# A Mamba mixer's input term built from scaled copies and transposes alone, with loads, columns and gates' products reordered

### Which function is being tuned?

```python
mod = _silu(c) @ wmod                      # shifts, scales, gates: 6 x 256
h = layernorm(x) * (1 + ca) + sa
h, gate = split(h @ in_proj_w.T)           # 512 each
h = silu(causal_conv4(h) + conv_b)
dt, B, C = split(h @ x_proj_w.T)           # 128, 16, 16
dt = softplus(dt @ dt_proj_w.T + dt_proj_b)
dA = exp(dt[..., None] * A)
dBu = (dt * h)[..., None] * B[:, :, None, :]
s = s * dA_t + dBu_t                       # scan over 1024 tokens, per width and state
y = sum_n(s * C) + h * D
x = x + ga * ((y * silu(gate)) @ out_proj_w.T)
```

### What was edited?

- dt*h*B from the third step on: all four chunks of a tile are transposes of ScalarE's scaled copies (`sw` has 4 chunks instead of 2). The first two steps use diagonals for all four chunks, the first by VectorE, the second by GpSimd. ScalarE no longer builds diagonals.
- The late half's dt*h is copied out of PSUM by VectorE instead of ScalarE.
- Loads: layer 0's first columns come on SyncE's queue behind the first half of x, and the second half of x behind the projection's weights. TensorE computes those columns ahead of the first transposes.
- The late half of the first layernorm is normalised by GpSimd, transposed in the middle of x_proj, and modulated later.
- The gates' products, their copy and their clamping go from before the scans to tile 16 and after.
- The late gate's silus go from tile 110 to behind the last tile, and the last step is multiplied by C block by block.

```diff
-ON_DVE = 0, 0, 2
+ON_DVE = 2, 0, 2
-BLOCK_A, BLOCK_B, BLOCK_C = 13, 35, 110
+BLOCK_A, BLOCK_B = 13, 37
+LATE_IN = 1, 2, 3, 4
+EARLY_GATE = 8, 10, 12, 13
+GATES = 16
+LATE_X = 21
-LATE_DT = 24, 26, 28, 30
+LATE_DT = 27, 29, 31, 33
-LATE_U = 48, 50, 52, 54
-LATE_GATE = 62, 65, 68, 71
+LATE_U = 50, 52, 54, 56
+LATE_GATE = 66, 69, 72, 75
...
-            db = sbt(during, "db", [P, DRING, HC, P])
-            sw = sbt(during, "sw", [P, 2, HC - DIAGS, E])
+            sw = sbt(during, "sw", [P, 2, HC, E])
+            db = sw[:, 1, 0:2, :].rearrange("p n (c t) -> p n c t", c=HC)
...
             load(ident[:], "ident", "ld_ident")
-            sp.dma_start(x[:, HC:TC, :], xv[:, HC:TC, :]).then_inc(s["ld_x1"], 16)
+            load(wcol0[:], "wcol0", "ld_mod0")
             load(small0[:], "small0", "ld_small")
             sp.dma_start(win[:, :, 0:E], d["win"][:, :, 0:E]).then_inc(s["ld_win"], 16)
+            sp.dma_start(x[:, HC:TC, :], xv[:, HC:TC, :]).then_inc(s["ld_x1"], 16)
...
-            keep_warm(30, 0)
+            keep_warm(20, 0)
+            pe.wait_ge(s["c_silu"], 1)
+            pe.wait_ge(s["ld_mod0"], 16)
+            mod_columns(7, [wcol0[:, k, :] for k in range(KC)], 0, 2, 0, 0).then_inc(s["mod_mm"], 1)
             pe.wait_ge(s["ld_ident"], 16)
             ln_transpose(0, 0, 0)
-            pe.wait_ge(s["ld_mod0"], 16)
-            pe.wait_ge(s["c_silu"], 1)
-            mod_columns(7, [wcol0[:, k, :] for k in range(KC)], 0, 2, 0, 0).then_inc(s["mod_mm"], 1)
-            ln_transpose(0, 0, 1)
...
-            mod_gates(0, wgate0, 1).then_inc(s["mod_mm"], 1)
             pe.wait_ge(s["ld_mix"], 32)
             for j in range(EC):
                 pe.wait_ge(s["hc_ready"], j + 1)
...
+                if j == 0:
+                    ln_transpose(0, 0, 1)
...
                 for c in range(HC):
                     dst = ps[:, 4 + i % 3, c * P:(c + 1) * P]
-                    if c < DIAGS or k == 0:
-                        last = mm(dst, uT[:, th * HC + c, j * P:(j + 1) * P], db[:, k % DRING, c, :], start=True, stop=True)
+                    if k < 2:
+                        last = mm(dst, uT[:, c, j * P:(j + 1) * P], db[:, k, c, :], start=True, stop=True)
                     else:
-                        last = nc.tensor.transpose(dst, sw[:, k % 2, c - DIAGS, j * P:(j + 1) * P], ident[:])
+                        last = nc.tensor.transpose(dst, sw[:, k % 2, c, j * P:(j + 1) * P], ident[:])
...
+                if i == GATES:
+                    pe.wait_ge(s["ld_mod"], 32)
+                    pe.wait_ge(s["constants_set"], 5)
+                    mod_gates(0, wgate0, 7).then_inc(s["mod_mm"], 1)
...
+            act.dma_start(alog[:], d["alog"]).then_inc(s["ld_alog"], 16)
             act.dma_start(cs[:], d["c"]).then_inc(s["ld_c"], 16)
-            act.dma_start(alog[:], d["alog"]).then_inc(s["ld_alog"], 16)
-            act.dma_start(wcol0[:], d["wcol0"]).then_inc(s["ld_mod0"], 16)
-            act.wait_ge(s["ld_c"], 16)
-            A(scs[:], cs[:], ACT.Silu).then_inc(s["c_silu"], 1)
             nc.scalar.preload_act_table_set("exp_and_others")
             act.wait_ge(s["ld_alog"], 16)
             then(A(alog[:], alog[:], ACT.Exp))
             then(nc.scalar.mul(aneg[:], alog[:], -1.0))
+            nc.scalar.preload_act_table_set("silu_and_others")
+            act.wait_ge(s["ld_c"], 16)
+            A(scs[:], cs[:], ACT.Silu).then_inc(s["c_silu"], 1)
             nc.scalar.preload_act_table_set("sqrt_and_others")
...
             for i in range(TILES):
                 decay(i)
                 k, j = i // EC, i % EC
-                if j == 2 and DRING <= k + 2 < STEPS:
-                    spread_b(k + 2)
+                if i - 2 in LATE_IN:
+                    last_tap(1, LATE_IN.index(i - 2))
                 if j == 3 and k + 2 < STEPS:
-                    times_b(k + 2, 2)
-                if j == 0 and 2 <= k + 1 < STEPS:
-                    times_b(k + 1, 3)
-                if i in (1, 2):
-                    times_b(1, i + 1)
-                if 5 <= i < 5 + EC:
-                    last_tap(1, i - 5)
+                    times_b(k + 2, 0)
+                if j < 3 and 2 <= k + 1 < STEPS:
+                    times_b(k + 1, j + 1)
...
-                if i == BLOCK_C:
-                    nc.scalar.preload_act_table_set("silu_and_others")
-                    act.wait_ge(s["dt_raw"], EC + HC)
-                    for c in range(HC, TC):
-                        A(gate[:, c, :], gate[:, c, :], ACT.Silu).then_inc(s["gate_silu"], 1)
-                    nc.scalar.preload_act_table_set("exp_and_others")
-
+
+            nc.scalar.preload_act_table_set("silu_and_others")
+            act.wait_ge(s["dt_raw"], EC + HC)
+            for c in range(HC, TC):
+                A(gate[:, c, :], gate[:, c, :], ACT.Silu).then_inc(s["gate_silu"], 1)
             nc.scalar.preload_act_table_set("sqrt_and_others")
...
+            def last_times_c(k):
+                pool.wait_ge(s[f"c_row{k % RING}"], 16 * (k // RING + 1))
+                for j in range(EC):
+                    pool.wait_ge(s["scan_done"], EC * k + j + 1)
+                    states = st_ring[:, k % RING, j, :]
+                    tt(states, states, cbc[:, k % RING, :], ALU.mult).then_inc(s["cmul_done"], 1)
```

More of the change, by code:

```diff
@@ L22 @@
 RING = 4
-DRING = 3
 NH = T // HT
@@ L140, in adaln_two_layers @@
         uT = sbt(mixer, "uT", [P, TC, E])
-        u = sbt(mixer, "u", [P, EC, HT])
+        u = sbt(mixer, "u", [P, 2, HT])
         wcol2 = [a[:, HC:HC + 3, :].rearrange("p c e -> p (c e)") for a in (uT, gate)]
+        wgate0 = [a[:, TC - 1, :] for a in (uT, gate)]
         c_sb = xn[0:NS, 0:HC, :].rearrange("p c d -> p (c d)")
@@ L147, in adaln_two_layers @@
         sign0 = xn[:, HC + 2:TC, :]
+        u_late = [u[:, 0, :], u[:, 1, :], sign0.rearrange("p c d -> p (c d)"), dtr]
         with ExitStack() as before:
             wcol0 = sbt(before, "wcol0", [P, KC, 2 * D])
-            wgate0 = sbt(before, "wgate0", [P, KC, 2 * D])
         with ExitStack() as during:
@@ L302, in adaln_two_layers @@
             "pool_step": "Pool",
-            "constants_set": "Pool: 4 ones, zeros, epsilons; 5 conditioning spread over columns",
+            "constants_set": "Pool: 4 ones, zeros, epsilons; 5 conditioning spread over columns; 9 late chunks of the first layernorm",
             "c_silu": "Act: silu of the conditioning",
@@ L317, in adaln_two_layers @@
             "ln_sd": "Act: a half's standard deviations",
-            "ln_scale": "DVE: the early half's factors and offsets",
+            "ln_scale": "DVE: a half's factors and offsets: first layernorm early, late, then the others' early halves",
             "ln_first": "DVE: an early chunk that DVE normalised",
             "ln_early": "Act: an early chunk that Act normalised",
-            "ln_norm": "DVE: a late chunk normalised",
+            "ln_norm": "DVE: a late chunk normalised, second and third layernorm",
             "ln_T": "PE: a half transposed",
@@ L338, in adaln_two_layers @@
             "dt_ready": "Act: softplus of a block of a half",
-            "skip_ready": "Pool: the skip weights as diagonal matrices, then B of the second and third step",
+            "skip_ready": "Pool: the skip weights as diagonal matrices, then B of the second step",
             "u_ready": "dt * h of a block of a half: early half by DVE, late half by Pool",
             "u_T": "PE: that transposed; then a chunk of y",
-            "uT_sb": "the same in SBUF: early half by DVE, late half by Act",
-            "db_ready": "a step's B on diagonals: the first by DVE, from the fourth by Act",
-            "sw_ready": "Act: a step's u times B, of the later chunks",
+            "uT_sb": "DVE: the same in SBUF",
+            "db_ready": "DVE: the first step's B on diagonals",
+            "sw_ready": "Act: a step's u times B, from the third step on",
             "dbu_mm": "PE: dt * h * B of a block in PSUM",
@@ L349, in adaln_two_layers @@
             "carry_ready": "Pool: a step's last states of the early half",
-            "cmul_done": "Pool: a step's states times C",
+            "cmul_done": "Pool: a step's states times C; of the last step each block",
             "sum_done": "PE: a block of them added up in PSUM",
@@ L544, in mod_gates @@
                 for k in range(KC):
-                    last = mm(ps[:, b, :], scb[:, l, k, :], w[:, k, :], start=k == 0, stop=k == KC - 1)
+                    last = mm(ps[:, b, :], scb[:, l, k, :], w[k], start=k == 0, stop=k == KC - 1)
                 return last
             def ln_transpose(n, base, th):
-                if th:
-                    pe.wait_ge(s["ln_norm"], HC * (n + 1))
+                if th and n == 0:
+                    pe.wait_ge(s["constants_set"], 5 + HC)
+                elif th:
+                    pe.wait_ge(s["ln_norm"], HC * n)
                 else:
@@ L555, in ln_transpose @@
```

(127 more changed lines are left out.)

44 lines of the change are left out of this document (21 added, 23 removed).

### What did one profiled run look like?

The page is one execution under the profiler, slowest core; times in us unless marked ns, Lnnn a source line. Parts: engine busy times, 40 slices in busy tenths (PEclk is TensorE's granted clock), DMA queues, the critical chain, the costliest instruction groups (busy, mean ns, idle before and its releaser), DMA issues.

```text
span 407.2 us, 6335 instructions; the slowest of 8 cores (399.0 to 407.2 us)
## 1 busy us (share of the span) xinstructions
PE 364.5 (90%) x2465; PEld 298.1 (73%) x2465; DVE 269.3 (66%) x422; ACT 232.7 (57%) x410; POOL 187.0 (46%) x98
## 2 busy tenths in 40 slices
PE   8799897998889999999999996979598989969885
PEld 3646654876788989779999996978585744639674
DVE  1465879566638277878897877962357657871665
ACT  4365676956789168867697879823214461223420
POOL 1108109975669457958588666960000002050042
PEclk9689999999999589999999998989899998989999
DMA  6940300101000101111131101000799000000000
GB/s 176 297 166 0 108 2 26 52 27 53 27 27 26 53 21 36 54 46 33 48 131 53 53 30 44 7 2 0 217 318 392 23 2 0 1 0 2 2 2 13
DMA packets 11340, 26.14 MB, mean 64 GB/s; under 512 B 2576, under 2 KB 4240, under 8 KB 10544
## 3 DMA queue, kind: packets, MB, share of 16 engines
q1 hardware_dynamic: 10880, 25.19, 19.1%
q10 hardware_dynamic: 432, 0.56, 0.5%
HBM read 25.55 MB, written 0.20 MB: 63 GB/s over the span
## 4 chain that ended last, share of the span: by engine, by line
PE 67%; ACT 14%; DVE 13%; issue 3%; DMA 2%; POOL 1%; POOLq 0%; ACTq 0%; DVEq 0%
PE ps L691 11%; PE ps L669 11%; PE ps L671 5%; DVE st_ring L1704 4%; PE ps L706 3%; PE ps L857 3%; ACT sw L1235 3%; ACT dA_ring L1215 3%; PE ps L538 3%; PE ps L558 2%; PE ps L581 2%; PE ps L574 2%; PE ps L615 2%; PE ps L1000 2%; DMA alog<-in_alog_dram 2%
## 5 line engine op out<-in xcount | busy, mean ns | idle before, releaser
L1514 POOL TENSOR_TENSOR st_ring<-st_ring,cbc 128x2048 f32<-128x2048 f32 x32 | 145.5, 4547 | 25.4 <-DVE st_ring L1704 23.9
L1704 DVE TENSOR_TENSOR_SCAN st_ring<-dA_ring,ps 128x512 f32<-128x512 f32 x64 | 75.5, 1211 | 38.0 <-PE ps L671 24.3
L669 PE MATMUL ps<-db,uT 128*128 128x128 f32 x528 | 83.0, 283 | 8.5 <-DVE st_ring L1704 8.5
L1704 DVE TENSOR_TENSOR_SCAN st_ring<-dA_ring,carry,ps 128x512 f32<-128x512 f32 x64 | 77.5, 1264 | 16.1 <-ACT dA_ring L1215 8.3
L1215 ACT ACTIVATE dA_ring<-dt_,aneg 128x512 f32<-128x512 f32 x128 | 87.7, 709 | 0.0
L669 PEld LDWEIGHTS ps<-db,uT 128*128 128x128 f32 x528 | 71.5, 197 | 15.2 <-DVE st_ring L1704 11.4
L691 PE MATMUL ps<-ident,st_ring 128*128 128x128 f32 x512 | 77.9, 283 | 2.4 <-POOL st_ring L1514 2.4
L1235 ACT ACTIVATE sw<-uT,bct 128x512 f32<-128x512 f32 x62 | 44.2, 713 | 54.1 <-PE ps L671 50.9
L691 PEld LDWEIGHTS ps<-ident,st_ring 128*128 128x128 f32 x512 | 63.5, 148 | 9.4 <-issue 6.1
L671 PE MATMUL ps<-ident,sw 128*128 128x128 f32 x248 | 48.6, 279 | 0.0
L671 PEld LDWEIGHTS ps<-ident,sw 128*128 128x128 f32 x248 | 32.3, 146 | 0.0
(11 more groups left out here) (326 smaller groups left out, 539.2 us busy)
## 6 DMA issues: line engine op xcount, KB each, us to landing
cbc<-c_rows SPq DMA_DIRECT2D x32, 256.0 KB, 3.2
w<-in_w_dram SPq DMA_DIRECT2D x3, 1600.0 KB, 22.0
x<-in_x_dram SPq DMA_DIRECT2D x2, 512.0 KB, 9.1
wmix<-in_win_dram SPq DMA_DIRECT2D x2, 512.0 KB, 11.9
wgate<-in_wgate_dram SPq DMA_DIRECT2D x2, 512.0 KB, 8.4
wg<-in_wg_dram SPq DMA_DIRECT2D x1, 1024.0 KB, 8.3
wu<-in_wu_dram SPq DMA_DIRECT2D x1, 1024.0 KB, 11.1
wd<-in_wd_dram SPq DMA_DIRECT2D x1, 1024.0 KB, 13.9
```

The costliest lines, as they stand in the source:

```text
L669: last = mm(dst, uT[:, th * HC + c, j * P:(j + 1) * P], db[:, k % DRING, c, :], start=True, stop=True)
L1514: tt(states, states, over(cbc[:, k % RING, :].unsqueeze(1), [P, EC, HT]), ALU.mult).then_inc(s["cmul_done"], 1)
L1704: V.tensor_tensor_scan(st_ring[:, r, j, :], dA_ring[:, i % (2 * EC), :], ps[:, 4 + i % 3, :], first, ALU.mult, ALU.add).then_inc(s["scan_d ...
```

### How fast was the old version?

| | us |
|---|---|
| median of 3 runs | 408.85 (406.77 to 409.61) |
| profiled execution | 408.7 |
| its span, slowest core (3); all cores | 407.2; 399.0 to 407.2 |
| busy: TensorE, weight loads, VectorE, ScalarE, GpSimd | 364.5, 298.1, 269.3, 232.7, 187.0 |
| 128 scans of VectorE | 75.5 + 77.5 |
| mean granted TensorE clock of core 3 | 0.947 |

### Did it help?

The kernel now needs 2.5% less time.

| | before | after |
|---|---|---|
| median | 408.18 us (406.77 to 409.61) | 398.07 us (397.37 to 407.30) |
| ratio of the times, 95% interval | 1 | 0.9746 (0.9694 to 0.9798) |
| profiled execution; span of its slowest core | 408.7; 407.2 (core 3) | 397.4; 395.5 (core 5) |
| busy: TensorE, VectorE, ScalarE, GpSimd | 364.5, 269.3, 232.7, 187.0 | 343.5, 268.7, 246.5, 192.2 |
| mean granted clock of that core | 0.947 | 0.937 |

Faster by 2.5%, some 10 us, where 25 were forecast. The run of 407.30 us fell in a second, slower state, in which the cores of one die show a lower clock, and the ratio leaves such runs out. The table divides the span of the slowest core by its scans, which run in the order of the tiles 0 to 127 on VectorE; each entry is the time from one scan's start to another's, and the last column is the time at half clock (1.2 GHz) among tiles 40 to 64.

The account below looks back on a forecast made before the run. The scan stage, 221 us and limited by TensorE, was taken to bound the kernel. 22 us from it, 3 ahead and 2 at the end took 408.9 to 382, set at 384 us for ScalarE's lost slack, between 372 and 397.

Parts of the forecast that it names:

- TensorE bounds the stage and that 25 us of its work go: Scan stage: TensorE, busy about 206 of 221 us, rarely waits; transposes and smaller shifts leave it about 182 us.
- the scan stage falls from 221 us to 199: First scan to the multiplication by C after the last: 221 us before, 199 forecast, 22 less.
- a sum of busy times, 182 us: Scan stage: TensorE's remaining work, about 182 us, below which the stage can't go.
- an allowance for waits "no cheaper" than before: Scan stage: waits between the engines cost 15 us of 221 before and get no cheaper; 199 us taken.
- ScalarE and TensorE then balance, with the scans close behind: Scan stage: ScalarE about 181 us, TensorE about 182; scans and GpSimd (4.5 us a step) close behind.
- 3 us come from ahead of the scans: Before the first scan: earlier input projection and gates' products (1.72 us) off the path save 3 us.
- The reason for holding back: Ahead of the scans: ScalarE's roots come later behind one more table load, so only 3 us were taken.
- splitting the last multiplication leaves a quarter of it, 2 us in all: Kernel's end: about a quarter of 4.52 us stays behind the last scan; table load and silus return some; 2 us.
- ScalarE's balance: Scan stage: 41 us more scaled copies, less 19.8 for diagonals and some 6 for late silus and evictions: about 181 us.
- The slower side, starved TensorE at half clock: Scan stage: ScalarE starves TensorE, clock falls to 0.5 over some 40 us or more; about 415 us; slower 0.03.

### Why was the prediction wrong in size?

The prediction was 384 us (372 to 397) and the kernel took 398.1, after 408.2: faster, as forecast, but by 10 us and not by 25. (A tile is one of the 128 scans, 128 x 512 each, with its input term and its sums.) Half clock below is 1.2 GHz, the lower of the two clocks of TensorE. The main cause of the miss is a new mutual wait of TensorE and VectorE in tiles 50 to 58, over four copies that VectorE makes behind its scans: with these copies moved ahead of the scans, and nothing else changed, the kernel took 391.3 us (ratio 0.9515 instead of 0.9746, some 9 us). The main cause of the gain is the input term by transposes: with two chunks of a tile built by diagonals again and all else kept, the kernel took 409.7 us (ratio 0.9975), so it is worth some 9 us. The ratios are to the kernel before on the same chip.

- **That TensorE bounds the stage and that 25 us of its work go.** Right in the main. Its busy time fell by 21 us (364.5 to 343.5) although its clock was lower, and at the end of the stage the chain of waits afterwards runs over ScalarE's copies and exponentials at 0.61 us each where TensorE stood before. TensorE did not leave the chain, though: between tiles 80 and 108 it holds 59% of it, after 94%.
- **That the scan stage falls from 221 us to 199.** This is the step that failed; it fell by 4 us (first scan to end of last: 220.9 to 217.2). It was worked out as a sum of busy times, 182 us, and an allowance for waits "no cheaper" than before. The allowance held no new wait, and the sum no new time at half clock: in the stage TensorE was busy 192.3 us and not 182, and stood idle 24.9 us where it had stood idle 14.6 before. The diff held the new wait: the late half's dt*h is copied out of PSUM by VectorE two tiles behind its transpose and behind that tile's scan, and TensorE asks for the copy at that very tile. Three waits of 2.0 to 2.5 us of TensorE, each followed by one of 1.7 to 3.0 us of VectorE, and a second spell at half clock behind them made tiles 40 to 64 9.0 us longer. With the copies on ScalarE the stretch took 45.2 us instead of 52.8, with the copies on VectorE ahead of the scan 41.7, and the scans together 206.2 us. Of the 18 us missing in the stage this is 11; with it gone the stage still took 7 us more than forecast, which is the next point. The Trainium skill (TensorE: Matmul & The Clock Gate, its first table) says that VectorE and ScalarE take their instructions strictly first in, first out; by that rule a copy behind a scan can't pass it, and the trace agrees, since each copy starts within 0.1 us of the end of the scan ahead of it.
- **That ScalarE and TensorE then balance, with the scans close behind.** Right in kind, but priced too well. From tile 80 to 108, 28 tiles lost 6.2 us of TensorE's work (0.22 us each) and only 2.6 us of time, 41.0 to 38.4. With half of ScalarE's copies left out the same stretch took 36.0 us, and there VectorE scans 17 tiles end to end at 1.19 us. So beside TensorE stood ScalarE, at 1.23 us a tile and 0.48 us for each copy of y, and close behind it two others: VectorE, whose 28 scans and one update of x (0.7 us) alone need 28 x 1.19 + 0.7 = 34 us, and TensorE's own remaining work, which filled 35.5 of the 36.0 us when half of ScalarE's copies were out. Which of these two stops the stretch there is not shown. The Trainium skill (DVE: opcode table, instruction layouts, handler registers and perf-mode slots, section 6) says that the built-in scan runs at half throughput; a plain copy of the same 128 x 512 takes 0.67 us here and a scan 1.22, so the trace agrees.
- **That 3 us come from ahead of the scans.** Near by size: it was 5.6 us on the slowest cores, of which the one before had 10.2 us at half clock there where six of the other seven cores had 3.4, and 3.6 us by the medians of the eight (42.1 to 38.6 us until the first scan). The reason for holding back was wrong: ScalarE's roots came earlier, at 9.15 us instead of 10.30. In both kernels they stand behind the later of two small loads on ScalarE's queue, which landed at 7.6 us instead of 8.4 with less work behind it, and the one table load more (1.28 us, from 4.66 us) ran while ScalarE waited for that load. The 1.72 us of the gates' products gave almost nothing of their own: from the start of the projection to the first scan it took 25.3 us instead of 25.8, for the transposes of the late half of x (1.0 us) now stand in that path.
- **That splitting the last multiplication leaves a quarter of it, 2 us in all.** The size was near (2.4 us behind the last scan), the reason was not: four multiplications still ended 4.9 us behind the last scan, because GpSimd finished the step before only when that scan ended. What went were TensorE's sums, 3.06 us to 0.66. The late silus themselves gave 3.8 us in tile 108 to 112 (9.16 to 5.41 us), a gain that was booked only as a part of ScalarE's balance.
- **The slower side, starved TensorE at half clock.** It came in part: 29 us at half clock in tiles 40 to 64 instead of 13.7 (17 to 33 over the cores, 0 to 14 before), but mostly by the mutual wait and not by ScalarE, since with the copies ahead of the scan it is 13.7 us again (10 to 17).

How much of the 11 us is the waits and how much the clock? No run took one away without the other, but the cores differ. Tiles 48 to 64, which hold the waits, took 31.2 us on the slowest core of the changed kernel (14.3 us at half clock), 29.3 on the core with the least (6.7 us), and 21.8 with the copies ahead of the scans (3.3 us). By an estimate from these some 7 us are the waits themselves and 2 to 3 the clock behind them; the remaining 1.7 us lie in tiles 40 to 48, ahead of the waits, where the first spell at half clock was longer on that core. What stays open is what the rest of the change gives when it stands alone.

### What carries over to other kernels?

A sum of busy times bounds a stage from below, but a change that moves an instruction to another engine has to be read by position as well: write down behind which instruction it comes to stand and at which point the consumer asks for it, and see that the consumer's lead over that engine survives. Moving it to the front of the same loop body was worth at least as much here as moving it to another engine: the scans took 206.2 us against 208.3 by the medians of the cores, though the intervals of the two kernels' ratios (0.9515 and 0.9592) overlap. When work is taken from the bounding engine, look for the next limits per tile, the relieved engine's own remaining work among them; here ScalarE and VectorE stood less than 0.1 us apart, 1.23 and 1.19 us a tile, and TensorE was busy 35.5 of 36.0 us once ScalarE was relieved too.

### What did the runs show of the hardware?

Transposes alone kept and restored TensorE's full clock. From 240 to 250 us of the changed kernel TensorE did nothing but transposes, busy 9.31 of 10 us, at a granted clock of 1.00, and at about 162 us the clock rose from 0.50 to 1.00 with only transposes since 155.6 us. The Trainium skill (TensorE: Matmul & The Clock Gate, Part 4: PE-mode transpose) says that transposes do not count as TensorE being busy in the same way and that the full clock doesn't engage for them; this trace of 128 x 128 float32 transposes does not agree, and the measurement decides.

Over the cores of one kernel, time in a stretch followed the time at half clock closely: tiles 40 to 64 before took 37.9 us with none, 40.8 to 41.5 with 6.8 and 43.6 to 43.7 with 13.7, so a microsecond at half clock cost 0.4 to 0.5 us there. Where TensorE stood waiting for part of the time it cost less: tiles 48 to 64 of the changed kernel took 29.3 us with 6.7 at half clock and 31.9 with 18.3, some 0.2 us for each. The other stretches of the changed kernel's scans agreed within 0.1 us over its cores.
